# Routing and a shared MLP, written out by pairs of chunks, with three routed tiles to five pairs

## The edit

The stage is written out without loops, over 36 pairs of chunks (9 steps of 4). The 192 input channels are contracted as 128 and 64 rows instead of 96 and 96. For that, DMAs at the head of the stage copy 32 channels below the first 96, and the other 64 channels twice, to partitions 0 to 63 and 64 to 127, in three stretches of tokens; the gate product uses one copy and the up product the other. The gate product of a pair has one PSUM bank and the up product the next, where before each chunk had one bank for both. VectorE routes three tiles in five pairs, one tile after the other, so that routing takes 30 of the 36 pairs; each tile's places are computed five pairs later, the second product of the MLP follows its step in three parts, five to seven pairs behind, with two hidden buffers. The one-hot rows are bfloat16, and the mask is a sum of three additions instead of one reduction. The copies of the input tiles and of the router's weights are gone; logits and rows of two tiles are read out in one instruction each. The last three tiles' places are computed in pair 32, and the table's small products stand between the last pairs' products.

```diff
+    ALL, LONG, REST = PAIRS * STEPS, 128, D - 128
+    TRIPLES = RT // 3
...
+            ("indexf", (128, (8,), F32)), ("hot", (128, (K, E), BF16)), ("mask", (128, (E,), BF16)),
+            ("total", (128, (E,), BF16)))} | {
+        "thirds": (128, (K // 2, E), BF16), "sixth": (128, (E,), BF16),
...
-    hidden = m.full[0:chunk, 5, 0:chunks * TWO].rearrange("p (k t) -> p k t", t=TWO)
-    names = ("ids", "act_turn", "dve_turn", "copied", "products", "rows_out", "stored0", "stored1", "scores", "choice", "best",
-             "index", "indexf", "hot", "mask", "total", "ranks", "picked", "done", "step", "weights", "places",
-             "count", "counted", "ends", "ended", "row_ready", "weighed", "scattered0", "scattered1",
-             "down_weights", "up", "silu", "hidden", "down", "added")
+    hidden = [m.full[0:chunk, 5 + 2 * j, 0:chunks * TWO].rearrange("p (k t) -> p k t", t=TWO) for j in range(2)]
+    xl, xr = m.full[:, 2, :], m.full[:, 6, :]
...
+    stretches = ((0, TWO), (TWO, 3 * TWO), (3 * TWO, T))
...
+    rank = lambda t: m.psum[:, 5, t % 3 * E:t % 3 * E + E]
+    bank = lambda p, q: 2 * (p % 2) + q
+    two = lambda t: t.rearrange("p (a t) -> p a t", a=2)
+    needed = lambda t: 5 * (t // 3) + (0, 1, 3)[t % 3]
...
-            sp.dma_start(down_weights, down_rows).then_inc(S["down_weights"], 16)
+            for k, (a, b) in enumerate(stretches):
+                sp.dma_start(xl[P:LONG, a:b], x[0:LONG - P, 1, a:b]).then_inc(spread[k], 16)
+                for q in range(2):
+                    sp.dma_start(xr[q * REST:q * REST + REST, a:b], x[LONG - P:P, 1, a:b]).then_inc(spread[k], 16)
+                if k == 0:
+                    sp.dma_start(down_weights, down_rows).then_inc(S["down_weights"], 16)
...
+            for i in range(STEPS):
+                sp.wait_ge(S["rows_out"], i + 1)
+                sp.dma_start(rows[i * TWO:i * TWO + TWO, :].rearrange("(a p) d -> p a d", a=2), s[f"row{i % 2}"]
+                             ).then_inc(stored[i % 2], 16)
...
+                        nc.tensor.transpose(row(j)[:, c * P:c * P + P], x[:, c, tile(t)], m.identity[0:P, 0:P])
                     for c in range(2):
-                        last = nc.tensor.matmul(logits(j), s[f"x{j}"][:, c, :], s["router"][:, c, :],
+                        last = nc.tensor.matmul(logits(j), x[:, c, tile(t)], w["router"][:, c, :],
                                                 start=c == 0, stop=c == 1)
-                    last.then_inc(S["products"], 1)
-
-            def ranks(i):
-                for j in range(2):
-                    t = 2 * i + j
+                last.then_inc(S["products"], 1)
...
-                        for q, each in enumerate((w["Wsg"], w["Wsu"])):
-                            for c in range(2):
-                                last = nc.tensor.matmul(up(n)[:, b, q * TWO:q * TWO + TWO],
-                                                        each[:, c, k * chunk:k * chunk + chunk], x[:, c, span(i, TWO)],
-                                                        start=c == 0, stop=c == 1)
-                    last.then_inc(S["up"], 1)
...
+            def ups(p):
+                i, n = divmod(p, PAIRS)
+                if i in first_of and n == 0:
+                    pe.wait_ge(spread[first_of[i]], 48)
+                if p >= 2:
+                    pe.wait_ge(S["hidden"], p - 1)
+                out = lambda q, a: m.psum[0:chunk, bank(p, q), a * TWO:a * TWO + TWO]
+                cols = lambda a: slice((2 * n + a) * chunk, (2 * n + a) * chunk + chunk)
+                at = slice(i * TWO, i * TWO + TWO)
+                for q in range(2):
+                    for a in range(2):
+                        nc.tensor.matmul(out(q, a), w["WL"][:, q, cols(a)], xl[:, at], start=a == 0, stop=False)
+                for a in range(2):
+                    for q in range(2):
+                        half = slice(q * REST, q * REST + REST)
+                        last = nc.tensor.matmul(out(q, a), w["WR"][half, cols(a)], xr[half, at],
+                                                start=False, stop=a == 1)
+                last.then_inc(S["up"], 1)
...
-            with pe.Fori(0, STEPS - 1) as i:
-                ups(i)
-                products(i + 1)
-                ranks(i)
-                down(i)
+            for p in range(ALL):
+                ups(p)
+                for i in range(1, STEPS):
+                    if p == needed(2 * i) - 3:
+                        products(i)
+                if p >= 7 and p % 5 == 2:
+                    ranks(p // 5 - 1)
+                if p >= 5:
+                    i, n = divmod(p - 5, PAIRS)
+                    if n < 3:
+                        down(i, *((0, 4), (4, 6), (6, 8))[n])
...
+                act.wait_ge(S["products"], i + 1)
+                if i >= 3:
+                    act.wait_ge(S["weights"], 2 * i - 4)
+                nc.scalar.activation(s[f"score{i % 3}"], m.psum[:, 6:8, 256:256 + E], ACT.Sigmoid
+                                     ).then_inc(S["scores"], 1)
+                if i >= 2:
+                    act.wait_ge(stored[i % 2], 16 * (i // 2))
+                nc.scalar.activation(s[f"row{i % 2}"], m.psum[:, 6:8, 0:D], ACT.Copy).then_inc(S["rows_out"], 1)
+
...
-                        nc.vector.tensor_reduce(s[f"mask{j}"], s[f"hot{j}"].rearrange("p k e -> p e k"), AXX,
-                                                ALU.add).then_inc(S["mask"], 1)
+            def mark(t):
+                each, thirds = s[f"hot{t % 6}"], s["thirds"]
+                dve.wait_ge(S["hot"], t + 1)
+                nc.vector.tensor_tensor(thirds, each[:, 0:K // 2, :], each[:, K // 2:K, :], ALU.add
+                                        ).then_inc(S["thirds"], 1)
+                dve.wait_ge(S["thirds"], t + 1)
+                nc.vector.tensor_tensor(s["sixth"], thirds[:, 0, :], thirds[:, 1, :], ALU.add).then_inc(S["sixth"], 1)
+                dve.wait_ge(S["sixth"], t + 1)
+                if t >= 6:
+                    dve.wait_ge(S["ranks"], t - 5)
+                nc.vector.tensor_tensor(s[f"mask{t % 6}"], s["sixth"], thirds[:, 2, :], ALU.add).then_inc(S["mask"], 1)
                 dve.wait_ge(S["mask"], t + 1)
                 dve.wait_ge(S["total"], t + 1)
-                dve.wait_ge(S["ranks"], t + 1)
-                nc.vector.tensor_tensor(s[f"total{1 - j}"], s[f"total{j}"], s[f"mask{j}"], ALU.add
+                nc.vector.tensor_tensor(s[f"total{(t + 1) % 6}"], s[f"total{t % 6}"], s[f"mask{t % 6}"], ALU.add
...
-            def tiles_of(i):
-                choose(i)
-                multiply(i, 0)
-                multiply(i, 1)
-                mark(i)
-                multiply(i, 2)
-                multiply(i, 3)
-                weigh(i)
-                place(i)
-                add(i)
+            def route(u, n):
+                a, b, c = 3 * u, 3 * u + 1, 3 * u + 2
+                now, past = u < TRIPLES, 1 <= u <= TRIPLES
+                if n == 0:
+                    if past:
+                        weigh(a - 1)
+                    if now:
+                        choose(a)
+                        hot(a)
+                if n == 1 and now:
+                    mark(a)
+                    weigh(a)
+                    choose(b)
+                if n == 2:
+                    if past:
+                        place(a - 3)
+                    if now:
+                        hot(b)
+                        mark(b)
+                if n == 3:
+                    if past and now:
+                        place(b - 3)
+                    if now:
+                        weigh(b)
+                        choose(c)
+                if n == 4:
+                    if past and now:
+                        place(c - 3)
+                    if now:
+                        hot(c)
+                        mark(c)
...
+            for p in range(ALL):
+                multiply(p)
+                if p >= 8 and p % PAIRS == 0:
+                    add(p // PAIRS - 2)
+                route(*divmod(p, 5))
+                if p == ALL - 4:
+                    place(RT - 2)
+                    place(RT - 1)
+                    count()
...
-               **{k: (P, (2, SHARED), F32, a["f3_" + k]) for k in ("Wsg", "Wsu")}, **route_constants(a, r4)},
+               "WL": (128, (2, SHARED), F32, a["f3_WL"]), "WR": (128, (SHARED,), F32, a["f3_WR"]),
```

More of the change, by code:

```diff
@@ L2526, in route_shared_block @@
     PAIRS = chunks // 2
+    ALL, LONG, REST = PAIRS * STEPS, 128, D - 128
+    TRIPLES = RT // 3
     s = carve(m.scratch[:], {f"{k}{j}": v for j in range(2) for k, v in (
[L2528 to L2531, removed]
+        ("row", (128, (2, D), F32)), ("choice", (128, (E,), F32)), ("best", (128, (8,), F32)),
+        ("index", (128, (8,), U32)), ("picked", (128, (K, E), F32)), ("ranked", (128, (K, E), F32)),
         ("rank", (128, (K,), F32)), ("silu", (chunk, (2, TWO), F32)))} | {
```

(203 more changed lines are left out.)

125 lines of the change are left out of this document (32 added, 93 removed).

## The program it belongs to

```python
# E = 128, IS = 928, K = 6, SCALE = 2.5, CAP = 192
sig = jax.nn.sigmoid(x.astype(jnp.float32) @ Wg.T)
choice = sig + e_bias[None, :]
...
topk_idx = jax.lax.top_k(scores_for_choice, K)[1]
topk_w = jnp.take_along_axis(sig, topk_idx, axis=1)
topk_w = topk_w / (topk_w.sum(-1, keepdims=True) + 1e-20) * SCALE
order = jnp.argsort(topk_idx.reshape(-1))
...
pos = jnp.arange(P) - starts[se]
buf_idx = jnp.where(pos < CAP, se * CAP + pos, E * CAP)
...
shared = jax.nn.silu(x @ Wsg) * (x @ Wsu) @ Wsd
return (routed + shared).reshape(B, S, H)
```

## The kernel as it stood

| | us |
|---|---|
| median of three runs (2627.24 to 2629.77) | 2629.03 |
| the profiled execution, its own time | 2642.58 |
| its span in the trace | 2640.8 |
| first instructions of the stage of the change | 2184.6 |
| its last indirect DMA starts | 2406.05 |
| first ScalarE instruction of the next stage | 2418.35 |

### Its profile

How to read it: one execution, slowest core, us unless ns; L and a number is a source line. 1 busy time by engine, 2 the same in 40 slices (tenths; PEclk the granted TensorE clock), 3 DMA queues, 4 the chain that set the end, 5 groups by cost and what they waited for, 6 DMA issues and landing times. The chain is left out here.

```text
span 2640.8 us, 39110 instructions
## 1 busy us (share of the span) xinstructions
PE 2159.0 (82%) x10708; PEld 1431.7 (54%) x10708; DVE 1276.5 (48%) x2160; ACT 1085.0 (41%) x2343; POOL 943.1 (36%) x826
## 2 busy tenths in 40 slices
PE   7977979799996898968677777636999969993995
PEld 5754634345554575435333333334888847882884
DVE  2647521488862233147699999640111136772111
ACT  0546242566652233345666666522322233220332
POOL 0000210066631000000388888452343413553665
PEclk9988989799998999989699999957999979996997
DMA  3002010100003101000000000004555530001765
GB/s 138 25 33 66 18 60 17 47 1 0 0 1 90 55 7 36 5 11 5 0 1 0 0 0 0 3 28 133 169 158 168 160 94 20 10 10 42 181 179 143
DMA packets 88724, 139.67 MB, mean 53 GB/s; under 512 B 32749, under 2 KB 67431, under 8 KB 85324
## 3 DMA queue, kind: packets, MB, share of 16 engines
q1 hardware_dynamic: 67688, 121.05, 14.3%
q0 software_dynamic: 20960, 17.72, 4.4%
HBM read 113.07 MB, written 23.89 MB: 52 GB/s over the span
## 5 line engine op out<-in xcount | busy, mean ns | idle before, releaser
L3449 DVE TENSOR_TENSOR scratch<-scratch,psum 128x512 f32<-128x512 f32 (+1 forms) x116 | 73.8, 637 | 484.5 <-ACT scratch L3427 484.5
L2445 POOL TENSOR_TENSOR scratch<-scratch 128x864 f32<-128x864 f32 x128 | 257.3, 2013 | 31.0 <-DVE scratch L2499 28.0
L2499 DVE TENSOR_TENSOR_SCAN scratch<-psum,scratch 128x864 f32<-128x864 f32 x128 | 250.4, 1956 | 22.0 <-POOL scratch L2425 5.1
L1557 POOL TENSOR_TENSOR scratch<-full,scratch 128x576 f32<-128x576 f32 x96 | 134.8, 1404 | 271.0 <-ACT scratch L1513 247.8
L2398 ACT ACTIVATE psum<-full,rates 128x280 f32 (+1 forms) x384 | 170.4, 486 | 113.6 <-DVE scratch L2499 113.6
L3375 PE MATMUL psum<-scratch,full 128*128 128x256 f32 (+1 forms) x928 | 212.9, 373 | 0.0
L2324 PE MATMUL psum<-scratch,identity 128*128 128x512 f32 (+1 forms) x512 | 208.6, 532 | 0.0
L3375 PEld LDWEIGHTS psum<-scratch,full 128*128 128x128 f32 (+1 forms) x928 | 162.2, 188 | 39.2 <-issue 27.6
L3294 POOL DMA_INDIRECT scratch<-rows,scratch x108 | 103.6, 959 | 212.5 <-PE psum L3357 185.7
L3427 ACT ACTIVATE scratch<-psum 128x512 f32<-128x512 f32 (+1 forms) x116 | 64.7, 557 | 246.8 <-PE psum L3379 246.8
L3390 PE MATMUL psum<-full,scratch 128*128 128x192 f32 (+1 forms) x928 | 154.6, 326 | 0.0
(11 more groups left out here) (494 smaller groups left out, 4211.6 us busy)
## 6 DMA issues: line engine op xcount, KB each, us to landing
full<-a_w SPq DMA_DIRECT2D x24, 1152.0 KB, 5.2
full<-f_Wgu SPq DMA_DIRECT2D x22, 696.0 KB, 5.3
full<-a_w SPq DMA_DIRECT2D x24, 576.0 KB
full<-f_W SPq DMA_DIRECT2D x16, 576.0 KB, 4.2
full<-f_Wdown SPq DMA_DIRECT2D x22, 348.0 KB
sums<-zeros SPq DMA_DIRECT2D x24, 288.0 KB
scratch<-patches SPq DMA_DIRECT2D x8, 864.0 KB, 4.5
full<-sums SPq DMA_DIRECT2D x24, 288.0 KB, 6.0
```

The costliest lines, as they stand in the source:

```text
L1557: nc.gpsimd.tensor_tensor(s[f"b{p % 2}"], delta[:, part(p):part(p) + 1, span(i, N)].broadcast_to([128, 2, N]), s[f"bc{p % AHEAD}"], ALU.mu ...
L2445: nc.gpsimd.tensor_tensor(s[f"b{q % 2}"], s["dtx"], s[f"bc{q % 2}"].broadcast_to([128, C, N]), ALU.mult).then_inc(S["b"], 1)
L2499: nc.vector.tensor_tensor_scan(flat(s[f"h{q % 2}"]), a[q % 2], flat(s[f"b{q % 2}"]), 0.0, ALU.mult, ALU.add).then_inc(S["scan"], 1)
```

## Measured

Change in run time: -1.2%.

The changed kernel takes 2598.47 us (median of four runs, 2595.93 to 2602.39) where the kernel before, run beside it, takes 2629.40 us: a ratio of 0.9877, with a 95% interval of 0.9855 to 0.9898. It is some 31 us faster.

The account below looks back on a forecast made before the run. TensorE was taken to bound the stage, with VectorE becoming the rival at 5.1 us a pair. Pairs and tail summed to a stage end near 2378 instead of 2407 us, 29 us less: 2600 us, range 2590 to 2616.

Parts of the forecast that it names:

- the sum: Changed stage: first five pairs about 20 us, next 25 some 130, TensorE's remainder about 25; end 29 us earlier.
- GpSimd's tail: Stage end before the change: last twelve indirect DMAs, one every 1.28 us, end 15 us later, with TensorE done.
- TensorE bounds the stage: Stage before the change: TensorE busy without a gap at full clock, a step taking 22.4 us.
- 0.58 of the 128-row price: First products: 64-row matmuls cost 33.4 us against 57.4 in the earlier MLP; a step's first products take about 11.0 us.
- the rival bound: VectorE in the changed stage: about 25.5 us for five pairs, 5.1 a pair, against TensorE's 5.0; TensorE waits a little.
- The end: Changed stage's end: TensorE near 2370 us, last three tiles' places near 2354, their 18 indirect DMAs to about 2378.
- The way to the slower side: VectorE's chain: 0.2 us per hand-over, some 45 in five pairs, adds 8 us to each of six triples; about 2648 us.

## Looking back

### Why the prediction was right

The forecast was 2600 us with a range of 2590 to 2616; 2598.47 us was measured. The main cause of the gain is what the forecast named, two savings that lie on the path one behind the other. The mechanism held; several sizes in the sum did not, and that they cancelled is luck, as the points below show. TensorE's first products became shorter: with the new split alone, in the old order, the kernel took 2612.97 us against 2630.32, and TensorE's last product of the MLP came 16.4 us earlier in the stage. The order took GpSimd's tail away: with the new order alone and the old split, the kernel took 2612.15 us, TensorE ended as late as before (206.0 us into the stage, before 207.1), and GpSimd's last indirect DMA ended 0.2 us after it instead of 15.3 us. The last tile's places, which had come 207 us into the stage, come at 171 us in the changed kernel.

Point by point:

- TensorE bounds the stage, and GpSimd's last twelve indirect DMAs run alone behind it: right. With the twelve left out of the kernel before, the time fell by 20.2 us, more than their 15.1 us, since the drain of GpSimd's queue behind them then ran beside VectorE's last work.
- Two 64-row matmuls on different row halves overlap and cost 0.58 of the 128-row price: right in kind, and in the busy share (0.57). With both on the same half, the kernel took 2625.64 us, 27.2 us more. The saving was sized too large: a step was to fall from 22.4 to 19.8 us, and with the split alone it took 20.6 us. The term that was too small is the first products of a pair: forecast at 2.75 us (a quarter of 11.0), measured at 2.97. They hold two changes between 128 and 64 rows, about 0.19 us each. Without these a pair would take 2.59 us (an estimate: eight starts for the 128 rows and four for the 64, 0.216 us apart, as matmuls of one row size are in the trace), so the share of 0.58 had some 0.16 of the 0.38 us in it and the rest was missing. The Trainium skill, in "TensorEngine Tiling (Array Packing)", section Key Properties, says that a change of the tiling mode drains TensorE; the trace agrees in so far as each change costs these 0.19 us. The same page, in Theoretical Speedup, gives up to twice the speed for 64 rows; with the changes in it, it was 1.8 times here (1.91 us against 1.05 for eight instructions), and twice between the changes, where two matmuls on different halves start every 0.216 us.
- VectorE would become the rival bound at 5.1 us a pair, and TensorE would wait a little: wrong in the second part. From the start of the eighth pair to that of the thirty-third TensorE took 5.05 us a pair (2202.26 to 2328.52 us, 25 pairs) and waited for VectorE not once; behind the head its only wait in the stage was 0.9 us, for VectorE's addition ahead of the last step's second product. VectorE was busy for 118.2 of these 126.3 us, 4.7 us a pair, so it stands close behind, but it does not lead TensorE: longer first products on TensorE, with VectorE's work unchanged, made the kernel 13.7 us slower. The forecast's pace was thus VectorE's, priced too high, and TensorE's own, priced too low at 5.0 us, came out beside it.
- The end: TensorE was to finish 185 us into the stage and GpSimd's last indirect DMA 193 us; they came at 188.2 and 190.2 us. That TensorE's end is only 3 us off is luck: the sum had 28 us up to the sixth pair, 130 for the next 25 pairs and 27 behind them, and 22.6, 128.1 and 37.6 us were measured. The last of these terms was some 10 us too short: behind the start of the thirty-first pair stand the first products of six pairs, 18 us, and, since the second product follows its step five to seven pairs late, 80 of its 288 matmuls, some 17 us. The last three tiles' places were forecast at 169 us and came from 167.0 to 171.1; the last 18 indirect DMAs began with the first of them at 167.6 us and took 22.6 us, where 23 was forecast.
- The way to the slower side, 0.2 us for each hand-over in VectorE's chain of dependent operations: it did not happen. In the changed kernel the next operation of a chain starts 0.03 to 0.04 us after the one that it waits for has ended (one of 0.95 us from 2284.22 us, the next at 2285.20 us).

The two halves of the change gave 17.4 and 18.2 us alone and 31 to 32 us together, with intervals of 5 to 6 us to either side; in the profiled executions the stage became 16.7 and 16.3 us shorter alone and 32.3 us together. So they add, because each engine follows the one before it: shorter products on TensorE let VectorE's pairs come sooner, and with them the places that GpSimd waits for. That they would go on adding is not shown: between its first and last indirect DMA in the changed kernel (2210.1 to 2358.7 us) GpSimd waited for places only 4.6 us in all, and for the last 36 not at all, so still shorter products may save little more. That was not tested.

### What to carry to other kernels

Look for the engine that works alone at the end of a stage, and ask which order of the others' work would have fed it earlier; here that was worth as much as the arithmetic saved. When a contraction is split to let two row halves overlap, count the changes between row sizes as well as the instructions, and group the matmuls so that there are few. And a run of each half of a change alone shows whether two savings add, which neither of the two traces does.

### What the runs showed of the hardware

The wait behind GpSimd's last indirect DMA was not expected. It is the same 11.2 to 11.3 us in all five profiled executions with 108 of them. In the change, the last instruction ends at 2358.68 us, the wait for its landing at 2359.9 us, and a drain of GpSimd's queue then takes 8.88 us, in which the trace shows no work on any engine. It took 7.90 us after 96 indirect DMAs and 3.01 us in an earlier stage with 36, so about 0.08 us for each of them; yet in another stage, with 104, it was 5.45 us, so the count is not all of it. In the changed kernel TensorE and VectorE are done more than 11 us before the drain is, and GpSimd waited for places only 4.6 us in its row. So for more than that in this stage GpSimd would have to start earlier, issue faster or drain for less time; none of these was tried.
